# A gated linear-attention layer: carried decays and their spreading copy issued by GpSimd instead of VectorE

## The chip, the core and the metric

The kernel is one program on one NeuronCore of a Trainium2 chip. The metric is the device time of one execution in microseconds (us); lower is better. The engines are named as the profile names them: PE (TensorE matmul), PEld (its weight load), DVE (VectorE), ACT (ScalarE), POOL (GpSimd) and SP (SyncE, which issues DMAs).

## The reference, cut to what matters

One sequence of 4096 tokens with 256 channels goes through a mixture-of-experts layer, a gated linear-attention layer, and the same mixture-of-experts layer again. Only the attention layer is touched. For each of 16 heads (64 key and 64 value columns) it runs a recurrence over the tokens:

```python
q, k, v = x @ W_q, x @ W_k, x @ W_v
a = sigmoid(x @ W_gate + b_gate)          # one decay per token, head and key column
def step(S, qkva):
    q_t, k_t, v_t, a_t = qkva
    S = a_t[..., None] * S + k_t[..., None] * v_t[..., None, :]
    o_t = einsum('bhk,bhkv->bhv', q_t, S)
    return (S, o_t)
out = scan(step, zeros, ...) @ W_o
```

## The kernel before

**Tiling.** The attention stage takes the 4096 tokens in 8 supertiles of 512 (4 chunks of 128). Within a supertile it goes through 8 pairs of heads, so there are 64 rounds; G = 8 s + g counts them. Within a chunk the recurrence is a masked matrix product. Between chunks the state S is carried by a short scan over time, one scan per pair: for each of 64 value columns it runs over 6 entries (a zero, the state that comes in, and what each of the 4 chunks adds), and multiplies by a factor for each entry. Those factors are products of decays at the chunks' ends; they are the same for all 64 value columns and differ by partition (key column).

**The steps of a pair, by function.**

- ACT `log_decay` (L859 to L869) makes the logarithm of the gate from the projection z in bank 2; DVE `sum_logs` (L1256 to L1261) sums the logarithms with two scans over 260 columns; ACT `decays` (L871 to L877) takes two exponentials, `near` (L875, semaphore `near_made`) and `far` (L877, `far_made`).
- DVE `scaled` (L1263 to L1279) waits for `far_made`, computes the six carried factors of the pair into `carry` with three tiny operations (L1268, L1269, L1271), and scales q and k by the decays with four operations at L1278 (q in bank 0, then k in bank 1), which read the projections in PSUM.
- PE `scores` (L638 to L652) turns the scaled keys (L643) and multiplies (L650); DVE `mask` (L1281 to L1290) masks the scores (L1289); PE `additions` (L654 to L666) makes what each chunk adds to the state (L664, `kv_done`).
- DVE `chain` (L1292 to L1309) spreads the six factors over 64 value columns (L1299, tile `factors`, 384 columns, one buffer), waits for its own copy and for `kv_done`, puts the state into bank 7 (L1301), scans (L1302), writes the four chunk states for the PE (L1306, twice, `state_ready`) and keeps the last state (L1308, `state_kept`).
- PE `outputs` (L668 to L683) waits for `state_ready`, multiplies the states (L676) and the values (L680); ACT copies the result as the high half, DVE `split_o` makes the low half (L1313).

**The order of the work** is written out by hand for each engine. DVE, in round g: chain(g-1), sum_logs(g+1), then in the first rounds statistics (L1231) and combine (L1185, two operations) for the next supertile or its variances, mask(g), scaled(g+1), split_o(g-1). PE, in round g: z of pair g+1 (except in the last round), scores(g), outputs(g-1), additions(g), q and k of pair g+1 (L609). ACT: log_decay(g+1), the turned keys, decays(g+1), the high half of the output.

**POOL's queue** holds, in attention, only the gathers: for each of 32 tiles of 128 tokens, two indirect DMAs (L433) fetch the rows of the first layer's experts into one of four buffers; from the fifth tile on they wait for `combined`, which DVE raises when it has added the tile that was in that buffer before (L1185).

The six factors, the copy and what follows it, as they stand:

```python
v.tensor_copy(carry[:, g % 2, 1:2], near[:, 0, 0, 0:1])
v.tensor_tensor(carry[:, g % 2, 2:SUPER + 1], near[:, 1:SUPER, 0, 0], near[:, 0:SUPER - 1, 1, HALF - 1], ALU.mult)
v.tensor_copy(carry[:, g % 2, SUPER + 1:SUPER + 2], near[:, SUPER - 1, 1, HALF - 1:HALF])
...
dve.wait_ge(qk_made, G + 1)
steps.after(v.tensor_copy(f, carry[:, g % 2, :].unsqueeze(1).to_broadcast([P, DH, SUPER + 2])))
dve.wait_ge(kv_done, G + 1)
steps.after(v.tensor_copy(kv[:, :, 1], state[:, g, :]))
```

Of the kernel before, what the change touches and what calls it, by code (L numbers as in the profile page):

```python
# [20 lines left out]
ALU = mybir.AluOpType  # L21
# [9 lines left out]
P = 128  # L31
# [3 lines left out]
TILES = T // P  # L35
# [3 lines left out]
TOPK = 2  # L39
# [16 lines left out]
DH = 64  # L56
NPAIR = HEADS * DH // P
SUPER = 4
NSUP = TILES // SUPER
# [3 lines left out]
HALF = P // 2  # L63
# [9 lines left out]
ATT_CLEARS = 7  # L73
# [16 lines left out]
def macaron(nc, x_in, w_q, w_k, w_v, w_gate, b_gate, w_o, router_w, router_b,  # L90
            w_fc, b_fc, w_g, b_g, w_proj, b_proj, out):
    with ExitStack() as ctx:
# [3 lines left out]
        def sem(name):  # L96
            return ctx.enter_context(nc.semaphore(name))
# [27 lines left out]
        carry = sb("carry", [P, 2, SUPER + 2])  # L125
# [57 lines left out]
        near, far = (t.rearrange("p (h a n) -> p a h n", h=2, a=SUPER) for t in (near_all, far_all))  # L183
# [8 lines left out]
        factors = part(temp, 1536, DH * (SUPER + 2))  # L192
        states = part(wide, 7736, DH * (SUPER + 2))
# [8 lines left out]
        got4 = part(halves, 30720, SUPER, TOPK, C).bitcast(F32)  # L202

        bank = [ctx.enter_context(nc.psum_tensor(f"bank{i}", [P, 512], F32)) for i in range(8)]
# [43 lines left out]
        rows_got = [sem(f"rows_got{i}") for i in range(TILES)]  # L248
        earlier_got = sem("earlier_got")
        row1_added, combined = sem("row1_added"), sem("combined")  # L250
# [13 lines left out]
        kv_done, state_ready, state_kept = sem("kv_done"), sem("state_ready"), sem("state_kept")  # L264
        o_done, ot_hi_made, ot_split = sem("o_done"), sem("ot_hi_made"), sem("ot_split")
        wo_done, wo_added = sem("wo_done"), sem("wo_added")
        stored = sem("stored")

        block = ctx.enter_context(nc.Block())

        def wait_past(eng, sem_, value):

            if not (isinstance(value, int) and value == 0):
                eng.wait_ge(sem_, value)
# [129 lines left out]
        @block.gpsimd  # L404
        def _(pool):
            steps = Steps(pool, pool_steps)
            steps.after(nc.gpsimd.memset(ident[:], 0.0))
            steps.after(nc.gpsimd.memset(causal[:], 1.0))
            steps.after(nc.gpsimd.memset(before[:], 1.0))
            nc.gpsimd.affine_select(out=ident[:], in_=ident[:], compare_op=ALU.not_equal, fill=1.0, base=0,  # L410
                                    pattern=[[-1, P]], channel_multiplier=1).then_inc(consts_made, 1)
            nc.gpsimd.affine_select(out=causal[:], in_=causal[:], compare_op=ALU.is_ge, fill=0.0, base=0,
                                    pattern=[[1, P]], channel_multiplier=-1).then_inc(consts_made, 1)
            nc.gpsimd.affine_select(out=before[:], in_=before[:], compare_op=ALU.is_gt, fill=0.0, base=0,
                                    pattern=[[1, P]], channel_multiplier=-1).then_inc(consts_made, 1)
            nc.gpsimd.iota(rank[:], [[-1, E]], base=E, channel_multiplier=0,
                           allow_small_or_imprecise_dtypes=True).then_inc(consts_made, 1)
            for r in range(2):

                for n, (k, first, tiles) in enumerate(BLOCKS):  # L420
                    pool.wait_ge(slots_made, r * len(BLOCKS) + n + 1)
                    if r == 0 and n == 0:
                        pool.wait_ge(cleared, CLEARS * 16)
                    for i in range(first, first + tiles):
                        j = k * TILES + i
                        pool.indirect_dma_start(expert_in,  # L426
                                                bass.IndirectOffsetOnAxis(ap=write_slot[:, j:j + 1], axis=0),
                                                xn[:, i, :], None, bounds_check=ROWS - 1,
                                                oob_is_err=False).then_inc(scattered[i // QT], 16)

                def gather(into, k, i, landed):
                    j = k * TILES + i
                    pool.indirect_dma_start(into, None, expert_out,  # L433
                                            bass.IndirectOffsetOnAxis(ap=read_slot[:, j:j + 1], axis=0)
                                            ).then_inc(landed, 16)

                def wait_stored(experts):

                    for b in range(2):
                        pool.wait_ge(y_stored[b], (experts * Y_TILES // 2 + 1) * 16)  # L440

                if r == 0:
                    wait_stored(E)
                    for i in range(TILES):
                        if i >= SUPER:
                            pool.wait_ge(combined, i - SUPER + 1)
                        for k in range(TOPK):
                            gather(got4[:, i % SUPER, k, :], k, i, rows_got[i % SUPER])
                else:


                    wait_stored(2 * E - 1)
                    for i in range(TILES):
                        if i == 0:
                            pool.wait_ge(fc_split, 2 * E * 8)
                        elif i == 4096 // C:
                            pool.wait_ge(proj_split, 2 * E * 4)
                        elif i == 6144 // C:
                            pool.wait_ge(xg_turned, 2 * E * NG)
                        gather(got[0][:, i, :], 0, i, earlier_got)  # L460
                    wait_stored(2 * E)
                    for i in range(TILES):
                        gather(got[1][:, i, :], 1, i, rows_got[i])
# [284 lines left out]
        def _(act):  # L748
# [90 lines left out]
            def attention():  # L839
# [31 lines left out]
                def decays(s, g):  # L871

                    G = s * NPAIR + g
                    act.wait_ge(log_summed, G + 1)
                    nc.scalar.activation(near_all, far_all, ACT.Exp, scale=-1.0).then_inc(near_made, 1)  # L875
                    act.wait_ge(near_made, G + 1)
                    nc.scalar.activation(far_all, far_all, ACT.Exp).then_inc(far_made, 1)  # L877
# [62 lines left out]
        def _(dve):  # L940
# [264 lines left out]
            def attention():  # L1205
# [57 lines left out]
                def scaled(s, g):  # L1263

                    G = s * NPAIR + g
                    dve.wait_ge(far_made, G + 1)

                    v.tensor_copy(carry[:, g % 2, 1:2], near[:, 0, 0, 0:1])  # L1268
                    v.tensor_tensor(carry[:, g % 2, 2:SUPER + 1], near[:, 1:SUPER, 0, 0], near[:, 0:SUPER - 1, 1, HALF - 1],  # L1269
                                    ALU.mult)  # L1270
                    v.tensor_copy(carry[:, g % 2, SUPER + 1:SUPER + 2], near[:, SUPER - 1, 1, HALF - 1:HALF])  # L1271
                    bq, bk = (bank[n][:].rearrange("p (a n) -> p a n", n=P) for n in (0, 1))
                    first, second = (slice(None), slice(None), 0, slice(1, HALF + 1)), (slice(None), slice(None), 1, lower)
                    q = qd[g % 2]
                    for o, i, w, part_, at in ((q, bq, far, lower, first), (q, bq, near, upper, second),
                                               (kd, bk, near, lower, first), (kd, bk, far, upper, second)):
                        dve.wait_ge(q_done if o is q else k_done, G + 1)
                        ins = v.tensor_tensor(o[:, :, part_], i[:, :, part_], w[at], ALU.mult)  # L1278
                    ins.then_inc(qk_made, 1)  # L1279
# [12 lines left out]
                def chain(s, g):  # L1292


                    G = s * NPAIR + g
                    by_value = "p (n c) -> p n c"
                    f, kv, st = (t.rearrange(by_value, n=DH) for t in (factors, bank[7][:, 0:DH * (SUPER + 2)], states))
                    dve.wait_ge(qk_made, G + 1)
                    steps.after(v.tensor_copy(f, carry[:, g % 2, :].unsqueeze(1).to_broadcast([P, DH, SUPER + 2])))  # L1299
                    dve.wait_ge(kv_done, G + 1)  # L1300
                    steps.after(v.tensor_copy(kv[:, :, 1], state[:, g, :]))  # L1301
                    steps.after(v.tensor_tensor_scan(states, bank[7][:, 0:DH * (SUPER + 2)], factors, 0.0,  # L1302
                                                     ALU.add, ALU.mult))
                    for h in range(2):
                        hp = slice(h * DH, (h + 1) * DH)
                        ins = v.tensor_copy(state_in[hp, :, hp].rearrange("p c n -> p n c"), st[hp, :, 1:SUPER + 1])  # L1306
                    ins.then_inc(state_ready, 1)
                    v.tensor_copy(state[:, g, :], st[:, :, SUPER + 1]).then_inc(state_kept, 1)  # L1308
                    dve.wait_ge(state_kept, G + 1)  # L1309
# [99 lines left out]
```

## Time and profile before

| What | Value |
|---|---|
| median of 3 runs | 2407.74 us (2407.22 to 2409.39) |
| the profiled execution's own time | 2403.1 us |
| its span, first to last instruction | 2401.4 us |
| mean granted TensorE clock | 0.925 of full speed |
| busy share of the span: PE, PEld, DVE, ACT, POOL | 84%, 75%, 56%, 49%, 11% |

The page shows one profiled execution. Its time is the device's own measure; the span is a little shorter, as it begins at the first instruction and ends at the last. Times in rows are us from the span's start unless they are marked ns. Attention takes the part from about 770 to 1600 us, a third of the whole. In a timeline row come the start, the duration, the engine, the line, the operation with what it writes and reads, how many were merged into the row, and in square brackets how long the engine had been idle and what ended that.

### The profile page before, as it was taken

What the parts mean: (1) busy time and instruction counts of PE and PEld (TensorE: products, weight loads), DVE (VectorE), ACT (ScalarE), POOL (GpSimd) and SP (SyncE); (2) the same over time, 40 slices, a digit from 0 to 9 for tenths busy, and PEclk for the clock granted to TensorE, in tenths of its full rate; (3) what the DMA queues carried; (4) which work ended last, traced back from release to release, by engine and by line L of the source; (5) the groups of instructions that cost most, each with busy time, mean ns of one, the idle gap of its engine ahead of it and who ended that gap; (6) DMA issues with size and microseconds to landing.
All of it is one profiled execution on the core that took longest, in us unless ns stands there. A gap on an engine that the chain in (4) does not pass through costs nothing.

```text
span 2401.4 us, 37764 instructions
## 1 busy us (share of the span) xinstructions
PE 2022.3 (84%) x13967; PEld 1792.5 (75%) x13968; DVE 1352.4 (56%) x3033; ACT 1186.0 (49%) x1927; POOL 266.6 (11%) x267
## 2 busy tenths in 40 slices
PE   5169999999995988989889898974299999999990
PEld 5158889898984777777777777774298899988890
DVE  6345555555455758576585857655155545555544
ACT  1055566655463646455464554621266556665530
POOL 1720000000002100001010000006400000000226
PEclk6579999999997999999999999985599999999995
DMA  6332221222122000000000000002411221222214
GB/s 257 107 138 80 96 96 44 70 96 96 47 77 65 19 5 14 12 8 19 1 19 5 14 1 2 1 1 79 168 45 71 96 79 44 72 94 96 77 59 140
DMA packets 95405, 150.86 MB, mean 63 GB/s; under 512 B 9583, under 2 KB 76678, under 8 KB 94068
## 3 DMA queue, kind: packets, MB, share of 16 engines
q1 hardware_dynamic: 83008, 116.46, 14.2%
q0 software_dynamic: 12288, 32.91, 4.4%
q8 instruction: 73, 1.20, 0.2%
q14 instruction: 36, 0.29, 0.0%
HBM read 98.84 MB, written 51.15 MB: 62 GB/s over the span
## 4 chain that ended last, share of the span: by engine, by line
PE 65%; DVE 11%; PEld 7%; POOL 6%; issue 5%; ACT 3%; DMA 1%; PEldq 1%; POOLq 0%; DVEq 0%; SPq 0%
PE bank L538 27%; PE bank L557 12%; PE bank L609 8%; PE bank L692 4%; PEld bank L557 4%; POOL expert_in L426 4%; PEld bank L538 3%; PE bank L633 3%; PE bank L676 3%; PE bank L680 3%; POOL halves L433 2%; DVE wide L1302 2%; PE bank L502 2%; DVE temp L1306 2%; DVE halves L1313 1%
## 5 line engine op out<-in xcount | busy, mean ns | idle before, releaser
L538 PE MATMUL bank<-halves 128*128 128x512 f32 (+2 forms) x3744 | 767.9, 365 | 22.4 <-DVE halves L1112 22.4
L538 PEld LDWEIGHTS bank<-halves 128*128 128x128 f32 x3744 | 647.0, 190 | 127.5 <-issue 24.7
L557 PE MATMUL bank<-halves 128*128 128x256 f32 (+1 forms) x3288 | 403.1, 283 | 3.0 <-issue 3.0
L557 PEld LDWEIGHTS bank<-halves 128*128 128x128 f32 (+1 forms) x3288 | 397.3, 189 | 5.7 <-issue 4.8
L794 ACT ACTIVATE temp<-bank,bias_now 128x512 f32<-128x512 f32 (+1 forms) x312 | 200.2, 642 | 365.4 <-PE bank L538 365.1
L1125 DVE SCALAR_TENSOR_TENSOR temp<-bank,bias_fc,temp 128x512 f32<-128x512 f32 (+1 forms) x312 | 216.1, 693 | 224.8 <-ACT temp L794 220.2
L609 PE MATMUL bank<-halves 128*128 128x512 f32 x1152 | 287.3, 401 | 2.0 <-DVE halves L1253 2.0
L1132 DVE TENSOR_TENSOR halves<-temp,halves 128x512 fp32r<-128x512 f32 (+1 forms) x312 | 198.0, 635 | 125.6 <-ACT halves L750 123.1
L609 PEld LDWEIGHTS bank<-halves 128*128 128x128 f32 x1152 | 212.7, 190 | 50.4 <-DVE halves L1253 2.4
L433 POOL DMA_INDIRECT halves<-expert_out,read_slot x96 | 104.6, 1090 | 1192.1 <-DMA expert_out<-rows 648.8
L750 ACT ACTIVATE halves<-temp 128x512 fp32r<-128x512 f32 (+1 forms) x313 | 184.9, 591 | 9.9
L1147 DVE TENSOR_TENSOR rows<-bank,rows 128x256 f32<-128x256 f32 (+1 forms) x160 | 66.8, 422 | 217.2 <-PE bank L557 191.1
L801 ACT ACTIVATE temp<-temp 128x512 f32<-128x512 f32 (+1 forms) x312 | 179.9, 577 | 0.2
L750 ACT ACTIVATE halves<-bank 128x512 fp32r<-128x512 f32 (+1 forms) x176 | 89.4, 541 | 180.5 <-PE bank L519 127.5
L750 ACT ACTIVATE halves<-wide 128x512 fp32r<-128x512 f32 (+1 forms) x196 | 115.5, 644 | 117.2 <-DMA wide<-in_L_ffn_w_gate 99.3
L426 POOL DMA_INDIRECT expert_in<-wide,temp x128 | 127.9, 999 | 381.5 <-DVE temp L1038 298.8
L519 PE MATMUL bank<-ident,wide 128*128 128x128 f32 x320 | 43.3, 276 | 125.4 <-DMA wide<-expert_in 125.4
L519 PEld LDWEIGHTS bank<-ident,wide 128*128 128x128 f32 x320 | 38.0, 144 | 130.0 <-DMA wide<-expert_in 126.3
L1100 DVE TENSOR_TENSOR halves<-wide,halves 128x512 fp32r<-128x512 f32 x128 | 81.8, 684 | 87.1 <-ACT halves L750 78.6
L867 ACT ACTIVATE wide<-bank,bias_gate 128x512 f32<-128x512 f32 x64 | 44.2, 690 | 158.8 <-PE bank L609 158.8
L676 PE MATMUL bank<-wide,temp 128*128 128x128 f32 x512 | 73.4, 287 | 54.2 <-DVE temp L1306 49.1
L1278 DVE TENSOR_TENSOR wide<-bank,wide 128x256 f32<-128x256 f32 x256 | 94.3, 417 | 31.9 <-PE bank L609 30.9
(160 smaller groups left out, 2247.6 us busy)
## 6 DMA issues: line engine op xcount, KB each, us to landing
expert_out<-rows SPq DMA_DIRECT2D x144, 128.0 KB, 1.7
wide<-in_L_ffn_w_c_fc SPq DMA_DIRECT2D x16, 1024.0 KB, 5.4
wide<-in_L_ffn_w_gate SPq DMA_DIRECT2D x16, 1024.0 KB, 7.4
wide<-in_L_ffn_w_c_proj SPq DMA_DIRECT2D x16, 1024.0 KB, 5.5
wide<-expert_in SPq DMA_DIRECT2D x32, 512.0 KB, 4.8
expert_in<-halves SPq DMA_DIRECT2D x9, 1024.0 KB
x<-in_L_attn_x SPq DMA_DIRECT2D x4, 1024.0 KB, 9.6
out_x<-x SPq DMA_DIRECT2D x32, 128.0 KB, 2.3
```

Of the source, the lines that this page charges most:

```text
L426: pool.indirect_dma_start(expert_in, bass.IndirectOffsetOnAxis(ap=write_slot[:, j:j + 1], axis=0), xn[:, i, :], None, bounds_check=ROWS - ...
L433: pool.indirect_dma_start(into, None, expert_out, bass.IndirectOffsetOnAxis(ap=read_slot[:, j:j + 1], axis=0)).then_inc(landed, 16)
L538: m = pe.matmul(bank[at + b][:, 0:w], a[:, kc, j * P:(j + 1) * P], v[:, kc, 0:w], start=(i == 0), stop=(i == len(ps) - 1))
L557: mm = pe.matmul(bank[4 + t % 2][0:m, 0:C], a[:, j, o:o + m], v[:, j, :], start=(k == 0), stop=(k == len(ps) - 1))
L609: m = pe.matmul(bank[at][:], a[:, kc, g * P:(g + 1) * P], v[:, kc, :], start=(i == 0), stop=(i == len(ps) - 1))
L676: pe.matmul(bank[5][:, c * P:(c + 1) * P], state_in[:, c, :], qd[g % 2][:, c, :], start=(c == 0), stop=False, skip_group_check=True)
L692: m = pe.matmul(bank[3 + b % 2][:, 0:C], a[:, g, b * P:(b + 1) * P], v[:, g, :], start=(i == 0), stop=(i == len(ps) - 1))
L750: return nc.scalar.activation(o, i, ACT.Copy)
L794: nc.scalar.activation(g_sb[b][:, 0:w], bank[2 + b][:, 0:w], ACT.Identity, bias=bias_now[:, j:j + 1]).then_inc(g_copied, 1)
L801: nc.scalar.activation(hg[b][:, 0:w], hg[b][:, 0:w], ACT.Silu).then_inc(silu_made, 1)
L1125: v.scalar_tensor_tensor(hg[b][:, 0:w], bank[b][:, 0:w], bias_fc[:, bass.ds(col, 1)], g_sb[b][:, 0:w], ALU.add, ALU.mult).then_inc(hg_made, 1)
L1132: v.tensor_tensor(s_lo[buf][:, j, 0:w], hg[b][:, 0:w], as_f32(s_hi[buf][:, j, 0:w]), ALU.subtract).then_inc(s_split, 1)
```

## The change

Three parts, all within attention.

- The three operations on `carry` leave DVE's `scaled` and the spreading copy leaves DVE's `chain`. Both are issued by POOL, in a new function `spread_carry`, once for each pair. POOL starts a pair's three operations when `near_made` says that `near` is there, waits for them (`carry_made`), waits until the pair before has kept its state (`state_kept`, so that its scan no longer reads the one buffer `factors`), and copies. DVE's `chain` waits for `factors_made` where it waited for `qk_made`, and no longer for its own copy.
- ACT's `decays` gets a second wait, for `carry_made` of the pair before, as it overwrites `near`.
- POOL's queue is written in a new order: the gathers of the first 8 tiles come first, and then the loop over supertiles and pairs, with the two gathers of one tile behind the copy of pairs 1 to 4 of each of the first six supertiles.

```diff
+                def spread_carry(s, g):
+                    G = s * NPAIR + g
+                    now = carry[:, g % 2, :]
+                    pool.wait_ge(near_made, G + 1)
+                    nc.gpsimd.tensor_copy(now[:, 1:2], near[:, 0, 0, 0:1]).then_inc(carry_made, 1)
+                    nc.gpsimd.tensor_tensor(now[:, 2:SUPER + 1], near[:, 1:SUPER, 0, 0], near[:, 0:SUPER - 1, 1, HALF - 1],
+                                            ALU.mult).then_inc(carry_made, 1)
+                    nc.gpsimd.tensor_copy(now[:, SUPER + 1:SUPER + 2],
+                                          near[:, SUPER - 1, 1, HALF - 1:HALF]).then_inc(carry_made, 1)
+                    pool.wait_ge(carry_made, 3 * G + 3)
+                    wait_past(pool, state_kept, G)
+                    nc.gpsimd.tensor_copy(factors.rearrange("p (n c) -> p n c", n=DH),
+                                          now.unsqueeze(1).to_broadcast([P, DH, SUPER + 2])).then_inc(factors_made, 1)
...
-                    for i in range(TILES):
-                        if i >= SUPER:
-                            pool.wait_ge(combined, i - SUPER + 1)
-                        for k in range(TOPK):
-                            gather(got4[:, i % SUPER, k, :], k, i, rows_got[i % SUPER])
+                    for i in range(2 * SUPER):
+                        gather_pair(i)
+                    pool.wait_ge(att_cleared, ATT_CLEARS)
+                    for s in range(NSUP):
+                        for g in range(NPAIR):
+                            spread_carry(s, g)
+                            if 0 < g <= SUPER and s + 2 < NSUP:
+                                gather_pair((s + 2) * SUPER + g - 1)
...
                     act.wait_ge(log_summed, G + 1)
+                    wait_past(act, carry_made, 3 * G)
                     nc.scalar.activation(near_all, far_all, ACT.Exp, scale=-1.0).then_inc(near_made, 1)
...
-                    v.tensor_copy(carry[:, g % 2, 1:2], near[:, 0, 0, 0:1])
-                    v.tensor_tensor(carry[:, g % 2, 2:SUPER + 1], near[:, 1:SUPER, 0, 0], near[:, 0:SUPER - 1, 1, HALF - 1],
-                                    ALU.mult)
-                    v.tensor_copy(carry[:, g % 2, SUPER + 1:SUPER + 2], near[:, SUPER - 1, 1, HALF - 1:HALF])
...
-                    dve.wait_ge(qk_made, G + 1)
-                    steps.after(v.tensor_copy(f, carry[:, g % 2, :].unsqueeze(1).to_broadcast([P, DH, SUPER + 2])))
+                    dve.wait_ge(factors_made, G + 1)
                     dve.wait_ge(kv_done, G + 1)
```

`gather_pair(i)` is the body of the old loop: it waits for `combined` as before and issues the two gathers of tile i.

## Rows read from the trace of the kernel before

**Rows 1.** Engines' busy us (and instructions), clock, DMA by stretch; 986 to 1084 us.

```profile
986.00:1084.00 98.00, 87.65 (x749) 73.91 (x748) 68.50 (x176) 54.65 (x75) 7.56 (x8) 1.00 0.04 12
```

**Rows 2.** Waits of PE in attention: us in total, times, longest.

```profile
PE bank L676 <- DVE temp L1306: 49.1, 48, 1.8
```

**Rows 3.** Chain that ended last, pieces out of attention: start, us, what.

```profile
805.80 0.28 DVE temp L1299
...
1011.02 0.03 DVE carry L1268
...
1011.19 0.43 DVE wide L1278 x2
...
1025.03 1.13 PE bank L676 x8
...
1027.65 2.96 PE bank L609 x12
...
1582.04 0.25 DVE temp L1299
```

**Rows 4.** Timeline of the third supertile, rounds 3 to 7, cut.

```profile
1022.47 0.35 DVE L1299 COPY temp<-carry 128x384 f32<-128x384 f32 x1
1022.85 0.23 DVE L1301 COPY bank<-temp 128x64 f32<-128x64 f32 x1
...
1024.91 0.22 DVE L1308 COPY temp<-wide 128x64 f32<-128x64 f32 x1
...
1025.03 1.13 PE L676 MATMUL bank<-wide,temp 128*128 128x128 f32 x8 [0.98 <-DVE temp L1306]
...
1025.30 0.70 DVE L1260 TENSOR_TENSOR_SCAN wide<-wide 128x260 f32<-128x260 f32 x1 [0.16 <-ACT wide L869]
...
1026.99 0.64 ACT L875 ACTIVATE wide<-wide 128x520 f32<-128x520 f32 x1
...
1030.63 0.76 DVE L1278 TENSOR_TENSOR wide<-bank,wide 128x256 f32<-128x256 f32 x2 [0.60 <-PE bank L609]
...
1040.08 0.76 DVE L1278 TENSOR_TENSOR wide<-bank,wide 128x256 f32<-128x256 f32 x2 [0.24 <-PE bank L609]
...
1054.16 1.13 PE L676 MATMUL bank<-wide,temp 128*128 128x128 f32 x8 [1.77 <-DVE temp L1306]
...
1063.60 1.13 PE L676 MATMUL bank<-wide,temp 128*128 128x128 f32 x8 [0.26 <-DVE temp L1306]
```

**Rows 5.** The four moved operations: duration in ns, min/median/max, first and last start.

```profile
L1268 DVE COPY carry<-wide x64: 122/142/154, 778.0 to 1572.5; 128x1 f32<-128x1 f32 x64
L1269 DVE TENSOR_TENSOR carry<-wide x64: 142/154/170, 778.0 to 1572.6; 128x3 f32<-128x3 f32 x64
L1271 DVE COPY carry<-wide x64: 137/147/160, 778.1 to 1572.6; 128x1 f32<-128x1 f32 x64
L1299 DVE COPY temp<-carry x64: 331/350/361, 795.7 to 1581.9; 128x384 f32<-128x384 f32 x64
```

**Rows 6.** Groups of POOL: busy us, mean ns, idle before.

```profile
L410 POOL TENSOR_SCALAR_AFFINE_SELECT ident<-ident 128x128 f32<-128x128 f32 x1 | 0.3, 284 | 0.2 <-POOL before L409 0.2
L416 POOL IOTA rank<- 128x8 f32 x1 | 0.1, 128 | 0.0
```

**Rows 7.** Timeline of the first indirect DMA on POOL, behind the iota.

```profile
47.45 1.14 POOL L426 DMA_INDIRECT expert_in<-wide,temp  x1 [44.80 <-DMA expert_in<-halves]
```

**Rows 8.** Waiting instruction of ACT's sequencer for the second of two waits.

```profile
L864 ACTq EVENT_SEMAPHORE  x63: 17/17/17, 784.3 to 1565.9; - x63
```

**Rows 9.** Timeline of gathers beside a long DVE operation with two SBUF inputs, and without.

```profile
745.24 1.87 POOL L433 DMA_INDIRECT halves<-expert_out,read_slot  x1 [0.30 <-issue]
746.19 2.29 DVE L1105 TENSOR_TENSOR halves<-temp,halves 128x2048 fp32r<-128x2048 f32 x1
...
749.60 0.94 POOL L433 DMA_INDIRECT halves<-expert_out,read_slot  x1 [0.30 <-issue]
```

**Rows 10.** DVE's normalising operation, 760 to 770 us: ns, min/median/max, first and last start.

```profile
L1247 DVE TENSOR_SCALAR rows<-x,wide x4: 394/401/625, 764.0 to 765.1; 128x256 f32<-128x256 f32 x4
```

More of the change, by code:

```diff
@@ L266, in macaron @@
         wo_done, wo_added = sem("wo_done"), sem("wo_added")
+        carry_made, factors_made = sem("carry_made"), sem("factors_made")
         stored = sem("stored")
@@ L440, in wait_stored, with gather_pair @@
                         pool.wait_ge(y_stored[b], (experts * Y_TILES // 2 + 1) * 16)
+                def spread_carry(s, g):
[11 more added lines that the diff above has]
+                                          now.unsqueeze(1).to_broadcast([P, DH, SUPER + 2])).then_inc(factors_made, 1)
+                def gather_pair(i):
+                    if i >= SUPER:
+                        pool.wait_ge(combined, i - SUPER + 1)
+                    for k in range(TOPK):
+                        gather(got4[:, i % SUPER, k, :], k, i, rows_got[i % SUPER])
                 if r == 0:
                     wait_stored(E)
-                    for i in range(TILES):
-                        if i >= SUPER:
-                            pool.wait_ge(combined, i - SUPER + 1)
-                        for k in range(TOPK):
-                            gather(got4[:, i % SUPER, k, :], k, i, rows_got[i % SUPER])
+                    for i in range(2 * SUPER):
[6 more added lines that the diff above has]
+                                gather_pair((s + 2) * SUPER + g - 1)
                 else:
@@ L1296, in chain @@
                     by_value = "p (n c) -> p n c"
-                    f, kv, st = (t.rearrange(by_value, n=DH) for t in (factors, bank[7][:, 0:DH * (SUPER + 2)], states))
-                    dve.wait_ge(qk_made, G + 1)
-                    steps.after(v.tensor_copy(f, carry[:, g % 2, :].unsqueeze(1).to_broadcast([P, DH, SUPER + 2])))
+                    kv, st = (t.rearrange(by_value, n=DH) for t in (bank[7][:, 0:DH * (SUPER + 2)], states))
+                    dve.wait_ge(factors_made, G + 1)
                     dve.wait_ge(kv_done, G + 1)
```

## The prediction

> **What bounds the kernel now.** The stretch view first: attention runs at the full granted clock, with PE busy for 87.65 of 98 us in a stretch of it and DVE for 68.50 [rows 1]. So neither engine is full; something makes PE wait. The waits name it: PE stands 48 times before the outputs of a pair (L676), 49.1 us in all, for DVE's L1306, the states that `chain` writes [rows 2]. 48 is six of eight rounds in each of 8 supertiles. The chain that ended last then shows the loop: outputs and q/k projections on PE (L676 to L609), the scaling of k on DVE (L1278), the split (L1313), L1299 to L1306 of `chain`, and the next outputs on PE. L1299 stands on that chain 49 times, from 805.80 to 1582.04 us [rows 3]: once for each of the 48 waits, and once in the last pair of all. One round takes 9.45 us (the k scalings at 1030.63 and 1040.08 are one round apart [rows 4]).
>
> **The copy leaves DVE.** L1299 starts at 1022.47, and L1301, which had to wait for it, at 1022.85 [rows 4]: 0.38 us of the loop, a little more than the copy's own 350 ns [rows 5]. Without it L1301 goes right behind L1313; its other inputs, the additions of L664, are a PE step that lies ahead of the q/k projections and is over by then. PE idles 0.98 us before L676 in an ordinary round, and 1.77 us in round 6, where four tiny operations stand ahead of the chain, but only 0.26 us in round 7, where PE turns the next supertile's x first [rows 4]. The gain of a round can't exceed the idle time: 5 x 0.38 + 0.26 = 2.16 us per supertile for the first seven. The last supertile turns no x; its six waits and its final chain give 7 x 0.38 = 2.66 us.
>
> **The three tiny operations leave DVE.** They take 142, 154 and 147 ns each but overlap [rows 5]: on the chain they cost 1011.19 - 1011.02 = 0.17 us [rows 3]. They lie on it only where DVE, not PE, set the pace, in round 1 of each supertile whose successor is still prepared: 7 x 0.17. Elsewhere DVE waits for PE's projection behind them, 0.60 us in round 3 and 0.24 us in round 4 [rows 4], so removing them only lengthens that wait; as slack they count below.
>
> Sum without any cost: 7 x (2.16 + 0.17) + 2.66 = **19.0 us**.
>
> **What POOL needs.** The trace has no POOL copy. The nearest rows are an affine select over 128 columns (284 ns) and an iota over 8 (128 ns) [rows 6], a slope of 1.3 ns a column: 128 + 376 x 1.3 = 617 ns for 384 columns. The ends are DVE's own 0.35 us [rows 5] and three affine selects, 0.85 us. I take 0.62, as the select too reads and writes. For each tiny operation 0.13 us, at most 0.28. A round then costs POOL 0.62 + 3 x 0.13, and in rounds 1 to 4 two gathers of 0.94 us with 0.30 us before each [rows 9]: 3.5 of 9.45 us.
>
> **The new waits.** POOL's copy waits for `state_kept`: L1308 ends at 1025.13, and the next L1301, now at 1022.85 + 9.45 - 0.38 = 1031.92, needs the result: 6.8 us of cover for 0.62 us. `near` is out earlier still: L875 ends at 1027.63 [rows 4], and the chain that uses it comes in the round after the next. Behind POOL's waits stand only the gathers. Their tile is wanted a supertile later, and the `combined` that they need is raised a round before, so they cost nothing; if that cover went, DVE would stop at L1185. ACT's second wait, for the pair before, is met: POOL has those three operations done one round earlier. Where an operation of ACT has two waits, the second is an instruction of its own, 17 ns [rows 8], so the table load still goes ahead of the wait for the sums. If it did not, `near` and `far` would come a table load later, still before the chain that needs them but eating DVE's slack; I put it at nothing. DVE's wait for `factors_made` takes the place of one that was there, with L1301, L1302, L1306 and then L676 behind it.
>
> **Side by side on SBUF.** What I can't read directly is whether a POOL copy holds DVE up. The rows show that the two engines do hinder each other: a gather beside a DVE operation with two SBUF inputs took 1.87 us instead of 0.94 [rows 9], and of DVE's first four normalising operations, in the start-up where gathers run, one took 625 ns against a median of 401 [rows 10]. So a delay of DVE lies between nothing and the whole POOL operation. I take it to be the overlap. In the new schedule, with PE's times held, L1308 ends 0.38 us earlier, at 1024.75, the copy runs from about 1025.05 to 1025.67 if POOL reacts in the 0.30 us that lies between its gathers [rows 9], and L1260, which must wait for ACT, would start at 1025.30 as before [rows 4]: delay 0.37 us. The slack behind it in round 3 is 0.60 + 0.17 - 0.38 = 0.39, so nothing is lost; in round 4 it is 0.24 + 0.17 - 0.38 = 0.03, and 0.34 is lost; in round 6 DVE goes on at once behind L1308, and up to 0.62 - 0.39 = 0.23 is lost. Seven supertiles: 7 x 0.57 = **4.0 us**.
>
> The Trainium skill, page "SBUF — State Buffer", section "Who interferes with whom", speaks against such a change: DVE and GpSimd share one pair of ports under an exclusive lock, and a DVE operation with two SBUF inputs stands behind a GpSimd operation that reads SBUF, whole, if that one starts first. It spares operations with one input in PSUM. By that rule the sum is the one with the 4.0 us taken off, and no better; by no contention at all it is 19.0 us. The trace agrees for the gathers (1.87 us against 0.94) and shows no case of a POOL copy.
>
> **The forecast.** 19.0 - 4.0 = 15.0 us, some 0.3 us a round. The profiled execution took 2403.1 us (its span is 1.7 us less), so it would take 2388.1. That execution lies 4.6 us below the median of the runs, 2407.74, against which I forecast: 2407.74 - 15.0 = **2392.7 us**. Where the stall goes: PE still waits for L1306, about 0.6 us a round, and DVE waits for ACT at L1260 instead.
>
> **The rivals.**
>
> - *Contention eats the gain.* If the carry operations too stand in DVE's way, 0.8 us of delay a round instead of 0.37, a round with slack 0.39 loses 0.41 (four of them) and round 4 loses 0.77: 2.4 us a supertile against 2.33 gained. Only the last supertile's 2.66 us are left: 2405 us, no change. For it: both kinds of hindrance that the rows show [rows 9, 10]. Against it: a large part of DVE's work in a round (L1278, L1289, L1302, L1313) reads PSUM, and 625 ns is one maximum beside a median of 401.
> - *Slower: DVE becomes the bound, behind POOL.* DVE works 9.45 - 0.60 - 0.16 = 8.69 us in a round [rows 4], 8.14 without what is removed. If POOL's four operations stop DVE for more than 1.31 us a round, DVE sets a round longer than today's. At the upper prices, 3 x 0.28 + 0.85 = 1.69, with all of it in DVE's way, a round grows by 0.38 us: 48 x 0.38 = 18 us, 2426 us. Against it: only L1260, L1261 and L1185 have two SBUF inputs, and much of POOL's work falls beside others.
> - *Slower: POOL is late.* If changing between gathers and ordinary operations reloads code, or the copy takes over 6.5 us, DVE waits in each chain; at 8 us a copy, 64 x 1.5 = 96 us, 2504 us. Against it: the first indirect DMA behind an iota took 1.14 us [rows 7], not microseconds more.
> - *The step is not what PE waits for.* If L1301 had another wait that ends with L1299, the loop would stay as it is: 2407.7 us. Against it: L1301 follows its copy's end by 0.03 us [rows 4].
>
> **How the numbers follow.** About 0.2% (4.8 us) is what a measurement of this kernel can tell from no change. Forecast 0.73; gain eaten 0.13; DVE behind POOL 0.07; POOL late 0.04; not the step 0.03. Hence faster 0.73, same 0.13 + 0.03 = 0.16, slower 0.07 + 0.04 = 0.11. The forecast's own range runs from no contention, 2407.7 - 19.0 = 2388.7 us, to a delay half-way to the first rival's, 0.58 us a round: four rounds lose 0.19 and round 4 loses 0.55, which leaves 7 x 1.0 + 2.66 = 9.7 us, 2398 us. The range that should hold 8 in 10 takes in the first rival and the fourth, leaves out the slower ones, and reaches below the first end by the 2.2 us that lie between the runs shown: 2386.5 to 2408 us.
>
> **What would show each step.** Right: L1301 starts within 0.1 us behind L1313's start-to-start place, PE's wait for L1306 falls from 49.1 to about 30 us, the round from 9.45 to about 9.1 us, the wait of DVE for ACT at L1260 grows by some 0.4 us a round, and POOL's copy takes 0.4 to 0.9 us and ends microseconds before L1301. Wrong: DVE waiting at L1301 for POOL; L1260 (700 ns now), L1261 or L1185 drawn out or starting late beside POOL's operations, with no wait for PE left at L1278; a table load of ACT behind the end of L1261; the round still 9.45 us long.

## The result, and the profile after

The changed kernel took 2379.39 us (median of 4 runs, 2377.47 to 2383.56) beside 2407.48 us for the kernel before (4 runs): a ratio of 0.9888, 95% interval 0.9869 to 0.9908. With more runs on another chip it was 0.9897 (0.9883 to 0.9912). By the two intervals it is faster by 21 to 32 us, where 15.0 us was forecast; 2379 lies under the range of 2386.5 to 2408. The direction and the place were right, the size was not.

The profiled execution took 2378.1 us; its span is 2376.4 us, 25.0 us less than before. The first state scan starts at 795.6 us (796.4 before) and the last at 1555.8 (1582.6): the stretch between them fell from 786.2 to 760.2 us. What lies ahead of the first scan became 0.8 us shorter, and what lies behind the last one 1.8 us longer. Lines have moved: L701 is now the outputs' matmul (L676 before), L1322, L1323, L1327 and L1329 are the chain's state write, scan, two copies and state kept (L1301, L1302, L1306, L1308), L1286 and L1287 the sums of logarithms (L1260, L1261), L1300 the scaling (L1278), L1334 the split (L1313), L448 to L455 POOL's new operations.

The waits in attention (engine, line, what it waited for: us in total, times, longest), which answer to [rows 2]:

```profile
POOL carry L448 <- ACT wide L901: 338.4, 45, 27.2
POOL temp L455 <- DVE temp L1329: 303.7, 56, 6.5
DVE wide L1286 <- ACT wide L894: 104.6, 55, 9.6
PE bank L701 <- DVE temp L1327: 29.7, 41, 1.4
DVE wide L1300 <- PE bank L634: 26.0, 46, 0.7
```

PE's wait for the chain fell from 49.1 us in 48 waits to 29.7 in 41, as forecast ("about 30"), and DVE never waits for POOL: the view has no line in which POOL ends a wait of DVE. POOL itself idles, for `near` and for the state.

POOL's operations in the profile after (duration in ns, min/median/max), which answer to [rows 5]:

```profile
L448 POOL COPY carry<-wide x64: 183/186/268, 777.1 to 1546.1; 128x1 f32<-128x1 f32 x64
L449 POOL TENSOR_TENSOR carry<-wide x64: 190/198/383, 777.2 to 1546.2; 128x3 f32<-128x3 f32 x64
L455 POOL COPY temp<-carry x64: 507/508/906, 777.6 to 1552.3; 128x384 f32<-128x384 f32 x64
```

One round in the timeline after, which answers to [rows 4]:

```profile
1013.62 0.68 DVE L1334 TENSOR_TENSOR halves<-bank,halves 128x512 fp32r<-128x512 f32 x1
...
1014.22 0.22 DVE L1322 COPY bank<-temp 128x64 f32<-128x64 f32 x1
...
1014.47 0.96 DVE L1323 TENSOR_TENSOR_SCAN wide<-bank,temp 128x384 f32<-128x384 f32 x1
...
1016.27 0.22 DVE L1329 COPY temp<-wide 128x64 f32<-128x64 f32 x1
...
1016.38 1.13 PE L701 MATMUL bank<-wide,temp 128*128 128x128 f32 x8 [0.58 <-DVE temp L1327]
1016.62 0.51 POOL L455 COPY temp<-carry 128x384 f32<-128x384 f32 x1 [5.30 <-DVE temp L1329]
...
1017.06 0.70 DVE L1286 TENSOR_TENSOR_SCAN wide<-wide 128x260 f32<-128x260 f32 x1 [0.57 <-ACT wide L894]
1017.30 1.25 POOL L434 DMA_INDIRECT halves<-expert_out,read_slot  x1 [0.18 <-issue]
1017.46 1.28 ACT L901 ACT_TABLE_LOAD   x1
1017.67 0.67 DVE L1287 TENSOR_TENSOR_SCAN wide<-wide 128x260 f32<-128x260 f32 x1
...
1021.98 0.76 DVE L1300 TENSOR_TENSOR wide<-bank,wide 128x256 f32<-128x256 f32 x2 [0.51 <-PE bank L634]
...
1025.42 1.13 PE L701 MATMUL bank<-wide,temp 128*128 128x128 f32 x8 [0.58 <-DVE temp L1327]
```

The state write follows the split's start by 0.60 us, the place where the copy stood before. PE idles 0.58 us, not 0.98. POOL's copy starts 0.13 us behind the kept state's end (1016.49), takes 0.51 us and is over at 1017.13, 0.07 us behind the start of L1286, which takes its usual 0.70 us. ACT's table load starts at 1017.46, ahead of L1287's end, so the second wait did not hold it back. A round takes 9.03 us (from these outputs at 1016.38 to the next at 1025.42) instead of 9.45.

### The profile page after: what moved, and what is told of

It reads as the page before. It is cut to its first block, busy times and chain, and to the rows that moved or that the text cites. A ratio compares the mean times of both kernels' runs of the same rounds, so it can differ in the third digit from the quotient of the medians.

```text
span 2376.4 us, 37948 instructions
## 1 busy us (share of the span) xinstructions
PE 2018.8 (85%) x13967; PEld 1792.0 (75%) x13968; DVE 1318.9 (56%) x2777; ACT 1186.4 (50%) x1927; POOL 341.6 (14%) x523
## 4 chain that ended last, share of the span: by engine, by line
PE 65%; DVE 10%; PEld 7%; issue 6%; POOL 6%; ACT 3%; DMA 1%; PEldq 1%; POOLq 0%; DVEq 0%; SPq 0%
PE bank L563 27%; PE bank L582 12%; PE bank L634 8%; PE bank L717 4%; PEld bank L582 4%; POOL expert_in L427 4%; PEld bank L563 3%; PE bank L658 3%; PE bank L701 2%; PE bank L705 2%; POOL halves L434 2%; PE bank L527 2%; DVE wide L1323 1%; PE bank L544 1%; DVE wide L1300 1%
## 5 line engine op out<-in xcount | busy, mean ns | idle before, releaser
L434 POOL DMA_INDIRECT halves<-expert_out,read_slot x96 | 112.7, 1174 | 674.5 <-DMA expert_out<-rows 648.3
L1300 DVE TENSOR_TENSOR wide<-bank,wide 128x256 f32<-128x256 f32 x256 | 94.9, 417 | 48.5 <-PE bank L634 26.0
L434 POOL DMA_INDIRECT wide<-expert_out,read_slot x32 | 32.4, 1012 | 553.3 <-DMA expert_out<-rows 543.9
```

The source lines that it names most:

```text
L434: pool.indirect_dma_start(into, None, expert_out, bass.IndirectOffsetOnAxis(ap=read_slot[:, j:j + 1], axis=0)).then_inc(landed, 16)
```

## The experiments

The measure that all runs share is the **stretch** from the first to the last state scan, read in each profiled execution, and the **steps**: the time from the first matmul of one pair's outputs to that of the next pair's. This table gives each step of the kernel before less that of the run, as the median over the first seven supertiles. Step 0 ends with the outputs of pair 1, step 6 with those of pair 7, step 7 with those of pair 0 of the next supertile:

```
run                     0     1     2     3     4     5     6     7   stretch
after                 0.57  0.41  0.42  0.41  0.42  0.39  0.25  0.07   760.2
a2 copy only          0.40  0.40  0.40  0.32  0.41  0.39  0.24  0.07   762.2
a3 carry only         0.17 -0.02  0.00  0.00  0.00  0.00  0.00  0.00   783.6
a4 no copy at all     0.58  0.40  0.42  0.41  0.41  0.39  0.26  0.07   760.2
b1 POOL copies 3x     0.57  0.39  0.40  0.26  0.40  0.39  0.25  0.07   761.8
b2 DVE copy 2x       -0.32 -0.40 -0.40 -0.40 -0.38 -0.41 -0.39 -0.08   806.4
b3 POOL pairs 6, 7    0.00  0.00 -0.01  0.01  0.02  0.37  0.25  0.07   780.8
b4 state write early  0.83  0.66  0.68  0.51  0.68  0.42  0.30  0.07   750.4
c1 short wait         0.01  0.00  0.00  0.01  0.82 -0.03  0.00 -0.01   777.3
c2 both moves         0.83  0.65  0.65  0.52  1.47 -0.05  0.33  0.07   748.2
```

The theory after the result: POOL's work is hidden wholly, the copy was on the path in more rounds than were counted, and a part of the difference comes from the clock. The rival: POOL does cost DVE the 4 us of the forecast, and something else (the carry operations in all rounds, the new order of the gathers) brings the rest.

**The change again.**

> The changed kernel once more, on the chip of the next three. All theories: the stretch from the first to the last state scan, 786.2 us in the profile before (of which some 3.2 us are two short stretches at the lower clock) and 760.2 us in the profile after, is again 760 +- 1.5 us, and the time is 22 to 31 us below the kernel before.

Measured: stretch 760.3 us; 2380.92 us beside 2406.52, ratio 0.9897 (0.9883 to 0.9912). It repeats, and the next three are read beside it.

**Only the copy moved.** The kernel after, without ACT's second wait, and with the carry operations back on DVE:

```diff
-                    pool.wait_ge(near_made, G + 1)
-                    nc.gpsimd.tensor_copy(now[:, 1:2], ...)   # and the two others
...
+                    v.tensor_copy(carry[:, g % 2, 1:2], near[:, 0, 0, 0:1]).then_inc(carry_made, 1)   # and the two others
```

> Only the spreading copy is moved to GpSimd; the three carry operations stay on VectorE. If the copy's own place in the chain is the gain: 1.2 us (7 x 0.17) slower than the full change, stretch 761 to 762 us. If the carry operations matter in every round: 0.15 us x 56 = 8 us slower, stretch 768.

Measured: 2380.88 us, ratio 0.9901 (0.9885 to 0.9916), stretch 762.2. The carry operations are worth 0.17 us in step 0, as the sum had it, and 0.09 in step 3, the round with the variances, where DVE had no slack. Nothing elsewhere: 8 us is out.

**Only the carry operations and the gathers' order moved.** The kernel after, with

```diff
-                    pool.wait_ge(carry_made, 3 * G + 3)
-                    wait_past(pool, state_kept, G)
-                    nc.gpsimd.tensor_copy(factors..., now...)
...
-                    dve.wait_ge(factors_made, G + 1)
+                    dve.wait_ge(carry_made, 3 * G + 3)
+                    steps.after(v.tensor_copy(f, carry[:, g % 2, :].unsqueeze(1).to_broadcast([P, DH, SUPER + 2])))
```

> Only the three carry operations and the new order of the gathers are moved; the spreading copy stays on VectorE. If the copy is the gain: as before but for 7 x 0.17 us, stretch 780 to 784 us. If the new order of the gathers brings a part of the gain: that part shows here, stretch clearly under 780.

Measured: 2403.98 us, ratio 0.9993 (0.9984 to 1.0002), stretch 783.6. Step 0 alone moves: seven times 0.17 is 1.2 of the 2.6 us that the stretch lost, and the rest is a stretch at the lower clock fewer than in the kernel before (below). The gathers' order brings nothing; the copy is the gain.

**No copy on any engine.** The kernel before, without L1268 to L1271 and L1299, and with `factors` set to zero once. It leaves out the carried states, and keeps the old order of the gathers and ACT's single wait.

> The kernel before with neither the carry operations nor the spreading copy on any engine; the factors are set to zero once, so the carried states are left out. GpSimd does its gathers alone. Theory that GpSimd's work is hidden: the same stretch as the full change, within 1 us (759 to 761). Theory of the forecast, contention of 0.57 us a supertile: 4 us shorter than the full change, 756.

Measured: 2381.15 us, ratio 0.9899 (0.9884 to 0.9913), stretch 760.2, and the same steps as the full change within 0.02 us. The state scans of the kernel before, the full change and this run (ns, min/median/max, first and last start):

```profile
L1302 DVE TENSOR_TENSOR_SCAN wide<-bank,temp x64: 956/956/958, 796.4 to 1582.6; 128x384 f32<-128x384 f32 x64
L1323 DVE TENSOR_TENSOR_SCAN wide<-bank,temp x64: 956/956/957, 795.6 to 1555.8; 128x384 f32<-128x384 f32 x64
L1298 DVE TENSOR_TENSOR_SCAN wide<-bank,temp x64: 956/956/958, 798.9 to 1559.1; 128x384 f32<-128x384 f32 x64
```

Taking the work away altogether gains no more than handing it to POOL. The forecast's 4.0 us of contention are not there.

**Three POOL copies instead of one.**

```diff
+                    for k in range(2):
+                        nc.gpsimd.tensor_copy(factors..., now...).then_inc(copies_made, 1)
+                        pool.wait_ge(copies_made, 2 * G + k + 1)
```

> The full change with GpSimd's copy made three times, each waiting for the one before; 1.1 to 1.3 us of GpSimd work more in each round, with over 4 us of cover left. If a GpSimd copy holds VectorE up for its length: VectorE's slack of 0.5 us a round is used up and some 0.6 us x 40 rounds = 24 us are added, stretch 784. If it only delays VectorE where the two meet on two SBUF inputs and that lies in the slack: 0 to 5 us added, stretch 760 to 765.

Measured: 2381.27 us, ratio 0.9900 (0.9884 to 0.9915), stretch 761.8: 1.6 us added, two thirds of it in step 3 (0.15 us, seven times), the rest 0.02 us here and there. Its timeline in round 2 of the third supertile (a line marked x2 groups two operations):

```profile
1011.75 1.44 POOL L457 COPY temp<-carry 128x384 f32<-128x384 f32 x2 [5.15 <-DVE temp L1334]
1012.19 0.70 DVE L1291 TENSOR_TENSOR_SCAN wide<-wide 128x260 f32<-128x260 f32 x1 [0.57 <-ACT wide L899]
1012.81 0.94 DVE L1292 TENSOR_TENSOR_SCAN wide<-wide 128x260 f32<-128x260 f32 x1
...
1017.12 0.76 DVE L1305 TENSOR_TENSOR wide<-bank,wide 128x256 f32<-128x256 f32 x2 [0.25 <-PE bank L639]
```

The two engines do hold each other up: the first two copies take 1.44 us instead of 1.07 (the first two of the program, at 781.17), and the second scan 0.94 instead of 0.67. But DVE's wait for the k projection falls from 0.51 to 0.25 us, by nearly the same 0.26: it comes out of slack, except in round 4, which has none.

**VectorE's copy twice.** The kernel before, with the line at L1299 repeated.

> The kernel before with VectorE's spreading copy made twice. If each copy stands wholly on the loop, 0.38 us x 56 to 63 rounds = 21 to 24 us are added (stretch 805 to 809). By the forecast's count of 48 waits and the last pair: 49 x 0.38 = 18.6 us, stretch 803.

Measured: 2425.23 us, ratio 1.0096 (1.0076 to 1.0115), stretch 806.4: 20.2 us more. This execution had one stretch at the lower clock where the kernel before had two (below), so the copy itself cost 1.6 us more than that, 21.8. A second copy costs 0.38 to 0.41 us in steps 1 to 6, 0.32 in step 0 and 0.08 in step 7. It is the upper count of rounds (six in full and two in part, not six) at the copy's full 0.40.

**Only pairs 6 and 7.** The kernel before, with the gathers in the new order, and with POOL making the copy for g of 6 and 7 and DVE for the others.

> The kernel before with only the copies of pairs 6 and 7 of each supertile on GpSimd. By the forecast's cap (0.26 us idle before the outputs of pair 6, none before those of pair 7): 7 x 0.26 + 2 x 0.38 = 2.6 us of the stretch. If the copy of pair 7 also stands on the path, behind the wait for the split output, and pair 6 gains its whole copy: 7 x (0.39 + 0.25) + 0.76 = 5.2 us. Read round by round from the starts of the outputs' matmuls: the outputs of pair 7 gain 0.25 us a supertile, or nothing.

Measured: 2400.32 us, ratio 0.9984 (0.9974 to 0.9993), stretch 780.8, 5.4 us less. Step 5 gains 0.37, step 6 gains 0.25 and step 7 0.07: pair 6 its whole copy, pair 7 a large part of it.

**A further step.** The kernel after, with the state's write taken out of the chain's head:

```diff
                     dve.wait_ge(kv_done, G + 1)
-                    steps.after(v.tensor_copy(kv[:, :, 1], state[:, g, :]))
...
                     ins.then_inc(state_ready, 1)
+                    if G + 1 < NSUP * NPAIR:
+                        steps.after(v.tensor_copy(kv[:, :, 1], state[:, (g + 1) % NPAIR, :]))
                     v.tensor_copy(state[:, g, :], st[:, :, SUPER + 1]).then_inc(state_kept, 1)
```

> The full change, and VectorE writes the next pair's incoming state into PSUM at the end of the chain before, not at the head of its own chain. If VectorE's chain still sets the outputs (PE idles 0.58 us there), about 0.25 us a round go, 40 to 48 rounds: 10 to 12 us below the full change, stretch 748 to 750. If GpSimd's copy or the additions of PE have become what the scan waits for: nothing goes.

Measured: 2368.1 us beside 2404.91, ratio 0.9849 (0.9836 to 0.9863), stretch 750.4, faster than both kernels. PE's wait for the chain in attention (us in total, times, longest) falls again:

```profile
PE bank L701 <- DVE temp L1326: 20.2, 41, 1.1
```

Steps 0, 1, 2 and 4 gain 0.25 us each; step 3 only 0.10, because DVE sets it, and step 5 only 0.03, because there PE's turn of x ends last.

**The clock.** The step table is a median; in the kernel before two single steps (step 5 of the first and of the fifth supertile) were 1.6 us longer than their like. Both lie behind the outputs of pair 5, which PE makes in round 6 after its longest wait:

```profile
846.88 1.13 PE L676 MATMUL bank<-wide,temp 128*128 128x128 f32 x8 [1.77 <-DVE temp L1306]
...
840.00:848.20 8.20, 6.43 (x48) 5.31 (x48) 6.80 (x21) 4.94 (x7) 0.00 (x0) 1.00 0.00 0
848.20:851.60 3.40, 3.40 (x35) 3.09 (x32) 2.89 (x10) 1.87 (x3) 0.00 (x0) 0.50 0.02 5
851.60:860.00 8.40, 7.29 (x67) 5.91 (x67) 5.84 (x13) 1.68 (x3) 0.00 (x0) 1.00 0.00 0
```

The last three are stretches of the kernel before (columns as in [rows 1]). For 3.4 us the granted clock is 0.50, which is 1.2 of 2.4 GHz; PE had stood idle 1.77 us until 846.88, the longest wait of the rounds. The profile after has no such stretch in attention until PE's wait for its last outputs. Three kernels ask whether the wait makes it: one without the long wait, one that also writes the state early, and one with a longer wait.

```diff
-                        if g == SUPER + 1 and not last:
-                            refine_deviation(s + 1)
...
                             elif g == SUPER + 2:
+                                refine_deviation(s + 1)
                                 normalise(s + 1)
```

This edit to the kernel before:

> The kernel before, with the four tiny operations that stand ahead of the chain in round 6 put behind it. PE's wait there should fall from 1.77 to about 0.98 us. If the stretches at the lower clock in attention follow that long wait (six in the four profiles so far where it was 1.77 us or more, none in the six where it was 1.4 us or less): none in attention here, and the stretch falls by 7 x 0.79 + 3.2 = 8.7 us, to 777.5. If they come at random in any round: one or two of 3.4 us somewhere in attention, stretch 779 to 781.

Measured: 2397.98 us, ratio 0.9973 (0.9962 to 0.9984), stretch 777.3 and no stretch at the lower clock in the rounds. Step 4 gains 0.82.

The same edit on top of the early state write:

> The full change, with the state written early and with the four tiny operations of round 6 behind the chain. Round 6's wait falls from 1.1 us by some 0.8: 7 x 0.79 = 5.5 us below the kernel with the state written early alone, stretch 745, time 2362 to 2363 us. If VectorE or ScalarE sets round 6 by then: 0 to 3 us.

Measured: 2366.86 us, ratio 0.9847 (0.9833 to 0.9861), stretch 748.2: 2.2 us, not 5.5. Step 4 gains 0.79 more, and step 5 gives 0.47 back, as the four operations now stand ahead of DVE's scaling in round 6, where DVE's wait for the k projection (0.47 us with the early write alone) is gone. It can't be told from the early write alone by its time.

The full change with those four operations done twice, which leaves the result what it was:

> The full change, with the four tiny operations of round 6 done twice, still ahead of the chain. PE's wait there becomes 1.4 + 0.8 = 2.2 us. The stretch grows by 7 x 0.8 = 5.6 us to 766. If a long wait brings the lower clock: on top of that one to three stretches of 3.4 us at the lower clock just behind the outputs of round 6, 1.6 us each (768 to 771). If not: none.

Measured: 2396.96 us, ratio 0.9961 (0.9948 to 0.9974), stretch 777.2. That is 17.0 us more of stretch than with the full change, for 5.6 us of added operations (step 4, 0.80 us longer, seven times). In all seven supertiles where the wait is 2.17 us, the clock falls right behind it; the wait and the stretches of the first of them (columns as in [rows 1]):

```profile
848.98 1.56 PE L701 MATMUL bank<-wide,temp 128*128 128x128 f32 x8 [2.17 <-DVE temp L1327]
...
840.00:849.50 9.50, 7.33 (x69) 6.15 (x65) 7.55 (x22) 6.79 (x10) 0.76 (x4) 1.00 0.01 2
849.50:852.90 3.40, 3.40 (x36) 3.17 (x36) 2.77 (x7) 1.92 (x4) 1.34 (x4) 0.50 0.02 5
852.90:860.00 7.10, 6.25 (x51) 4.93 (x49) 5.23 (x12) 0.97 (x3) 0.10 (x1) 1.00 0.00 0
```

Step 5 is 1.55 us longer each time, together 10.9 of the other 11.4 us. The seven falls are not seven independent trials: they start 102.40 us apart, all six times, while the waits ahead of them are 102.2 to 102.6 us apart. So the wait alone does not set the moment of a fall, and when the wait comes seems to count beside how long it is. With as long a wait but another period, 105.6 us, VectorE's copy made twice had one fall in seven.

## Why the prediction was wrong in size

**What held.** What bounds attention, the copy's place in the loop, POOL's cover (a copy of 0.51 us with over 6 us to spare), the harmless second wait of ACT, the gathers, the carry operations' 0.17 us in round 1, and PE's remaining wait (29.7 us) came as written. DVE's wait for ACT at L1286 grew from 0.16 to 0.57 us a round. None of the slower rivals came; more contention than the full change has, tried with three copies, cost 1.6 us.

**The step that failed first: "Seven supertiles: 7 x 0.57 = 4.0 us".** The run without any copy shows the term as 0. The copy takes 0.51 us, not 0.62, and POOL reacts in 0.13 us, not 0.30, so in the ordinary rounds, round 4 included, it ends as L1286 starts and both scans keep their 0.70 and 0.67 us. In round 6 they do meet, as the timeline of the changed kernel shows:

```profile
1044.42 0.70 DVE L1286 TENSOR_TENSOR_SCAN wide<-wide 128x260 f32<-128x260 f32 x1
1044.52 0.91 POOL L455 COPY temp<-carry 128x384 f32<-128x384 f32 x1 [6.44 <-DVE temp L1329]
...
1045.04 0.94 DVE L1287 TENSOR_TENSOR_SCAN wide<-wide 128x260 f32<-128x260 f32 x1
...
1049.88 0.76 DVE L1300 TENSOR_TENSOR wide<-bank,wide 128x256 f32<-128x256 f32 x2 [0.53 <-PE bank L634]
```

POOL's copy is drawn out by 0.40 us behind the first scan, and the second scan by 0.27 behind the copy, and DVE still waits 0.53 us for PE later in the round. The prediction set a delay of up to 0.62 us there against a slack of 0.39, and let 0.23 run through; the delay was 0.27, and the slack took it.

The Trainium skill, page "SBUF — State Buffer", section "Who interferes with whom", says of a VectorE operation with two SBUF inputs and a GpSimd operation that reads SBUF that the later one stands until the earlier is done. The trace agrees that the later one is held up (0.91 us for 0.51, 0.94 for 0.67), but not that it stands until the end: the copy ends 0.31 us behind the end of the first scan, sooner than its own 0.51, and the second scan 0.55 behind the end of the copy, sooner than its own 0.67. What the prediction made of it, a loss, hung on its estimates of length and start.

**The second: "The gain of a round can't exceed the idle time: 5 x 0.38 + 0.26".** Steps 0 to 4 gained 2.23 us, 0.16 more than 5 x 0.38 + 0.17. With the copy alone moved they gained 1.93, so only 0.03 of the 0.16 is the copy's; the rest is the carry operations', 0.09 of it in step 3, where the prediction had put them down as slack (DVE has none there once the copy is gone). Pair 6 gained 0.39, not 0.26: the idle time in brackets is counted from the modelled end of the matmuls ahead, and the outputs can start before that (in the profile after, L701 starts at 1053.34, and the turn that stands ahead of it ends at 1053.46). And pair 7, put at nothing since PE shows next to no idle time before its outputs, gained 0.25 + 0.07. In the kernel before the outputs of pair 7 wait for the split of pair 6's output, which DVE makes right behind the chain of pair 7. Its timeline shows that split, and its chain that ended last (start, us, what) shows PE's start 0.09 us of "issue" behind PE's own work:

```profile
1069.84 0.69 DVE L1313 TENSOR_TENSOR halves<-bank,halves 128x512 fp32r<-128x512 f32 x1
```

```profile
1066.22 4.33 PE bank L609 x18
1070.55 0.09 issue
1070.63 1.13 PE bank L676 x8
```

The split ended at 1070.53 and the projection at 1070.55, and the view names the later one only. The run with pairs 6 and 7 alone shows these gains by themselves. Together 0.16 + 0.13 + 0.32 = 0.61 us a supertile, 4.3 us, and the last supertile gave 2.83 instead of 2.66. So 19.0 becomes 23.4 us. PE's waits, which fell by 19.4 us, do not show the difference.

**What neither the sum nor a rival had: the clock.** The profiled execution of the kernel before held two stretches at half clock behind round 6's wait, 3.1 us in all, and the changed kernel none. That the wait's fall from 1.77 to 1.38 us did this is likely, not shown: over all profiles 13 of 35 waits of 1.77 us or more were followed by a fall, and none of 56 waits of 1.39 us or less in these rounds. How many falls an execution holds is in part luck. At the end of attention the lower clock lasted longer after the change than before:

```profile
1585.50:1589.00 3.50, 3.50 (x24) 3.18 (x24) 0.00 (x0) 0.00 (x0) 0.00 (x0) 0.51 0.00 0
1557.80:1568.00 10.20, 7.92 (x42) 7.32 (x43) 1.42 (x3) 1.88 (x2) 0.00 (x0) 0.50 0.00 0
```

From the start of the last outputs to the end of the output projection it took 18.9 us instead of 16.95, so 2.0 were taken back; in the run with no copy at all, where the lower clock lasted 3.4 us again, it took 16.9. With 0.3 us ahead of the first outputs: 23.4 + 3.1 - 2.0 + 0.3 = 24.8 of the 25.0 us of span.

**The rest is scatter.** The forecast for the profiled execution was 2388.1 us, and it took 2378.1: 10.0 us off. The median was 13.3 us off (2379.4 against 2392.7), because the profiled execution before lay 4.6 us below the median that the forecast was set against, and the one after only 1.3 below its own.

## What to carry to other kernels

An operation on the loop's path is worth its whole start-to-start time on an otherwise idle engine, if that engine has microseconds of cover; here contention that fell into slack cost nothing, so set each delay against the slack of its own round before it is subtracted. When counting the rounds that gain, don't take an idle time in brackets as a cap, nor a missing one as proof that nothing waits: look which two things end within a tenth of a microsecond. Then look at what stands at the head of the same chain: here one more write could be moved out of it, for another 10 us of the stretch.

## What the runs showed of the hardware

- TensorE's clock fell to half for 3.4 us right behind one long wait inside a busy stage: in one or two of seven supertiles where PE had waited 1.77 or 1.78 us (the kernel before, a3, b3), seven times in seven where it had waited 2.17 us in the full change with the four operations doubled, and never in the rounds where it had waited 1.39 us or less (the full change and its repeat, a2, a4, b1, b4, c1, c2). The length of the wait is not the whole of it: with VectorE's copy made twice it was 2.18 us and the clock fell once in seven. Each time cost 1.6 us. When the wait comes seems to count too (the seven falls lie at equal distances, to 0.01 us); what decides stays open.
- GpSimd's copy of 128 x 384 elements took 0.51 us, and a copy of a single column 0.19, against 0.35 and 0.14 on VectorE [rows 5].
- In the full change the first gather behind a copy, issued beside VectorE's scans, took 1.25 us instead of the 0.94 that all gathers of attention took before; the scans beside it kept their 0.70 and 0.67 us.
- Where a GpSimd copy of 0.51 us and VectorE's scans with two SBUF inputs met (round 6 of seven supertiles), the copy took 0.91 us and the second scan 0.94 instead of 0.67.
